# A stencil on VectorE: three products in one wide operation, rows' operands first

**Trace summary.** The page is one execution under the profiler, slowest core; times in us unless marked ns, Lnnn a source line. Parts: engine busy times, 40 slices in busy tenths (PEclk is TensorE's granted clock), DMA queues, the critical chain, the costliest instruction groups (busy, mean ns, idle before and its releaser), DMA issues.

```text
span 419.7 us, 8875 instructions
## 1 busy us (share of the span) xinstructions
PE 382.3 (91%) x2278; PEld 343.3 (82%) x2279; DVE 325.6 (78%) x720; ACT 257.1 (61%) x617; POOL 184.7 (44%) x285
## 2 busy tenths in 40 slices
PE   7797795999999899999999999999999999969891
PEld 5786684989988898989898989898998989857660
DVE  0268898898759898979894898989894948794443
ACT  1532564566848595958685595959583855744651
POOL 0103270516346473737370646465643707553442
PEclk9898996999999999999999999999999999998997
DMA  6997594739168675868685659594955713332524
GB/s 209 327 352 198 195 352 90 252 59 284 30 237 138 232 151 207 178 235 140 216 167 169 112 123 267 119 272 101 277 104 226 141 15 44 66 51 34 83 27 100
DMA packets 43726, 69.01 MB, mean 164 GB/s; under 512 B 9266, under 2 KB 35890, under 8 KB 39602
## 3 DMA queue, kind: packets, MB, share of 16 engines
q1 hardware_dynamic: 30194, 55.46, 37.1%
q0 software_dynamic: 12784, 12.32, 25.0%
q10 hardware_dynamic: 720, 0.87, 0.6%
HBM read 64.41 MB, written 4.19 MB: 163 GB/s over the span
## 4 chain that ended last, share of the span: by engine, by line
PE 47%; DVE 17%; ACT 9%; issue 9%; DMA 8%; POOL 7%; SPq 2%; ACTq 1%; POOLq 0%; DVEq 0%
PE o_ps L1030 13%; PE h_ps L1002 10%; PE l2o_ps L1002 4%; DMA x_sb<-in_rows 3%; PE l2h_ps L1002 3%; PE l2h_ps L1080 3%; POOL rstd L407 3%; DMA p_plus<-edges 3%; DVE stats L775 2%; ACT r L543 2%; PE l_ps L1137 2%; PE l_ps L1116 2%; PE l_ps L1138 2%; DVE r L769 2%; PE l_ps L1129 2%
## 5 line engine op out<-in xcount | busy, mean ns | idle before, releaser
L1030 PE MATMUL o_ps<-wo_sb,hT 128*128 128x256 f32 x512 | 117.3, 384 | 2.3 <-DVE f L798 2.3
L1030 PEld LDWEIGHTS o_ps<-wo_sb,hT 128*128 128x128 f32 x512 | 96.2, 192 | 15.0 <-issue 2.5
L543 ACT ACTIVATE r<-r,norm_shift,rstd 128x256 f32<-128x256 f32 x96 | 52.5, 594 | 82.9 <-POOL norm_shift L409 80.7
L404 POOL TENSOR_TENSOR veps<-mv,eps_sb 128x2 f32<-128x2 f32 x34 | 16.0, 471 | 179.1 <-DVE mv L782 178.0
L1002 PE MATMUL h_ps<-xT_hi,wi_lo 128*128 128x256 f32 x256 | 74.2, 290 | 7.6 <-DVE wi_lo L834 3.8
L1002 PE MATMUL h_ps<-xT_lo,wi_hi 128*128 128x256 f32 x256 | 73.0, 285 | 0.0
L1002 PE MATMUL h_ps<-xT_hi,wi_hi 128*128 128x256 f32 x256 | 72.9, 285 | 0.0
L574 ACT ACTIVATE hT<-h_ps,wo_sb 128x256 f32<-128x256 f32 x128 | 53.0, 468 | 19.1 <-PE h_ps L1002 12.8
L1002 PEld LDWEIGHTS h_ps<-xT_hi,wi_lo 128*128 128x128 f32 x256 | 49.6, 194 | 9.3 <-issue 7.1
L1002 PEld LDWEIGHTS h_ps<-xT_lo,wi_hi 128*128 128x128 f32 x256 | 49.7, 194 | 0.1
L1002 PEld LDWEIGHTS h_ps<-xT_hi,wi_hi 128*128 128x128 f32 x256 | 49.7, 194 | 0.0
(11 more groups left out here) (131 smaller groups left out, 920.2 us busy)
## 6 DMA issues: line engine op xcount, KB each, us to landing
wo_sb<-in_wo SPq DMA_DIRECT2D x15, 1028.0 KB, 7.3
wi_sb<-in_wi SPq DMA_DIRECT2D x15, 1024.0 KB, 5.1
xT_sb<-in_xT SPq DMA_DIRECT2D x16, 256.0 KB, 2.8
x_sb<-in_x SPq DMA_DIRECT2D x16, 256.0 KB, 6.0
rows_sb<-in_rows SPq DMA_DIRECT2D x16, 256.0 KB, 6.8
x_sb<-in_rows POOLq DMA_DIRECT2D x16, 256.0 KB, 7.8
x<-in_rows POOLq DMA_DIRECT2D x16, 256.0 KB, 6.2
y<-in_rows POOLq DMA_DIRECT2D x15, 256.0 KB, 6.4
```

The lines of the kernel that those rows point to most:

```text
L404: nc.gpsimd.tensor_tensor(veps[k][:], mv[k][:, :, 1], eps_sb[k][:], ALU.add).then_inc(done, 1)
L543: nc.scalar.activation(r[k][:, s], r[k][:, s], ACT.Identity, bias=shift[k][:, s:s + 1], scale=rstd[k][:, s:s + 1]).then_inc(norm_act[k], 1)
L1030: mm = nc.tensor.matmul(o_ps[:, s, :], hT[at.buf][:, it, s * P:(s + 1) * P], wo_sb[at.buf][:, it * H:(it + 1) * H], start=(it == 0), stop= ...
```

**Old kernel.**

| | before |
|---|---|
| time, median of 3 runs | 421.04 us |
| profiled execution, its own time | 421.63 us |
| span of the profiled execution | 419.7 us |
| TensorE matmuls, busy | 382.3 us (91%) |
| VectorE, busy | 325.6 us (78%) |
| ScalarE, busy | 257.1 us (61%) |
| GpSimd, busy | 184.7 us (44%) |
| VectorE product of 128 x 256 float32 (line 820), mean | 422 ns |
| VectorE product of 128 x 512 float32 (line 887), mean | 684 ns |

**Task.**

```python
def _L1_cond_ref(f, A_grid, B_grid, dt):
    ...
    Af = A_grid[None] * f[:, None]
    Bf = B_grid[None] * f[:, None]
    gradv_Af = _grad(Af[:, 0], 1) + _grad(Af[:, 1], 2)
    gradvv_Bf = _grad2(Bf[:, 0], 1) + _grad2(Bf[:, 1], 2) + _grad(_grad(Bf[:, 2], 2), 1) + _grad(_grad(Bf[:, 2], 1), 2)
    df = -gradv_Af + gradvv_Bf * 0.5
    f_new = f + df * dt[:, None, None]
    return jnp.maximum(f_new, 0.0)
...
x = _L0_cond_ref(...)   # expert MLP (256 -> 1024 -> 256), layer norm
x = _L1_cond_ref(x, L1_cond_A_grid, L1_cond_B_grid, condB_dt)
x = _L2_cond_ref(...)   # one of three MLPs, or none, by the token's condition, layer norm
x = _L3_cond_ref(...)   # adapter with an expert matrix, layer norm
```

**Modification.** The stencil's three grids for the rows lie side by side in one tile (`g_rows`), those for the columns in another (`g_columns`), and one operation of 128 x 1536 multiplies each set by the token. The signs are arranged so that one operation of 128 x 1024 adds `dq` to `p_plus` and to `p_minus`. The coefficients of the four columns at each end are multiplied into the grids once, in the start (`g_ends`), so that each token needs one small product and one reduction for each direction. The rows' operands are formed first, then the low part of `x2`, then the columns. The low part of the weights is made in two operations of 128 x 1024 instead of four of 128 x 512, except for the first token. The stencil's VectorE operations for a token go from 19 to 10.

```diff
-PREP_STEPS, PREP_ROWS = 19, 15
+PREP_STEPS, PREP_ROWS = 10, 5
...
+                dve.wait_ge(grid_step, 7)
+                for result, k, factor in ((g_ends[:, 0], 0, g_rows[:, 0]), (g_ends[:, 1], 1, g_columns[:, 0]),
+                                          (v_ends[:], 2, g_columns[:, 1])):
+                    nc.vector.tensor_tensor(result, ends_sb[:, :, k].unsqueeze(1).to_broadcast([P, ST, 2, 4]),
+                                            end_columns(factor), ALU.mult).then_inc(grid_step, 1)
+                dve.wait_ge(grid_step, 10)
+                nc.vector.tensor_tensor(g_ends[:, 1], g_ends[:, 1], v_ends[:], ALU.add).then_inc(grid_step, 1)
...
             def split(at):
...
-                for c in range(CHUNKS):
-                    cols = slice(c * CHUNK, (c + 1) * CHUNK)
-                    dve.wait_ge(split_act, base + c + 2)
+                width = 1 if isinstance(at.n, int) and at.n == 0 else 2
+                for c in range(0, CHUNKS, width):
+                    cols = slice(c * CHUNK, (c + width) * CHUNK)
+                    dve.wait_ge(split_act, base + c + width + 1)
                     nc.vector.tensor_tensor(wi_lo[:, :, cols], wi_sb[:, :, cols], wi_hi[:, :, cols].bitcast(F32),
-                                            ALU.subtract).then_inc(split_step, 1)
+                                            ALU.subtract).then_inc(split_step, width)
...
-            def stencil_products(at):
-                ...
-            def stencil_operands(at):
-                ...
+            def stencil_rows(at):
 
                 base = PREP_STEPS * at.n
                 dve.wait_ge(ln_step[0], LN_STEPS[0] * (at.n + 1))
...
                 wait(dve, l1_mm, at.n)
+                nc.vector.tensor_tensor(q_p[:], g_rows[:], f[:].unsqueeze(1).to_broadcast([P, 3, ST, H]), ALU.mult
+                                        ).then_inc(prep_step, 1)
+                nc.vector.tensor_tensor(end_terms[:, 0], g_ends[:, 0], end_columns(f), ALU.mult).then_inc(prep_step, 1)
                 dve.wait_ge(prep_step, base + 1)
+                nc.vector.tensor_tensor(dq[:, :, 1:H - 1], q_p[:, 0, :, 2:H], q_p[:, 0, :, 0:H - 2], ALU.subtract
                                         ).then_inc(prep_step, 1)
+                dve.wait_ge(prep_step, base + 2)
+                nc.vector.reduce_sum(dq[:, :, 0:H:H - 1], end_terms[:, 0], AXIS_X).then_inc(prep_step, 1)
                 dve.wait_ge(prep_step, base + 4)
+                nc.vector.tensor_tensor(q_p[:, 1:3], q_p[:, 1:3], dq[:].unsqueeze(1).to_broadcast([P, 2, ST, H]), ALU.add
                                         ).then_inc(prep_step, 1)
+
+            def stencil_columns(at):
+
+                base = PREP_STEPS * at.n + PREP_ROWS
+                nc.vector.tensor_tensor(uvw[:], g_columns[:], f[:].unsqueeze(1).to_broadcast([P, 3, ST, H]), ALU.mult
                                         ).then_inc(prep_step, 1)
+                nc.vector.tensor_tensor(end_terms[:, 1], g_ends[:, 1], end_columns(f), ALU.mult).then_inc(prep_step, 1)
+                dve.wait_ge(prep_step, base + 1)
+                nc.vector.tensor_tensor(uvw[:, 2, :, 1:H - 1], uvw[:, 2, :, 1:H - 1], uvw[:, 0, :, 2:H], ALU.add
                                         ).then_inc(prep_step, 1)
+                dve.wait_ge(prep_step, base + 2)
+                nc.vector.reduce_sum(uvw[:, 2, :, 0:H:H - 1], end_terms[:, 1], AXIS_X).then_inc(prep_step, 1)
+                dve.wait_ge(prep_step, base + 3)
+                nc.vector.tensor_tensor(uvw[:, 2, :, 1:H - 1], uvw[:, 2, :, 1:H - 1], uvw[:, 1, :, 0:H - 2], ALU.add
+                                        ).then_inc(prep_step, 1)
...
-                    stencil_products(ln0)
+                    stencil_rows(ln0)
                     if not is_step(j, odd, 3):
                         x2_low(l2)
-                    stencil_operands(ln0)
+                    stencil_columns(ln0)
```

More of the change, by code:

```diff
@@ L94, in stencil_constants @@
         plus[S - 1 - n, S - 1], minus[S - 1 - n, S - 1] = far[n], near[n]
+    minus = -minus
     lo, hi = slice(0, P), slice(P, S)
@@ L98, in stencil_constants @@
     tiles = [plus[lo, lo], plus[hi, hi], minus[lo, lo], minus[hi, hi], np.eye(P, dtype=np.float32)]
-    ends = np.array(near + far + far[::-1] + near[::-1], np.float32)
-    return np.ascontiguousarray(np.stack(tiles, 1)), np.ascontiguousarray(np.broadcast_to(ends, (P, 16)))
+    slope = [-3.0, 4.0, -1.0, 0.0]
+    ends = np.array(slope + near + far + [-v for v in slope[::-1]] + far[::-1] + near[::-1], np.float32)
+    return np.ascontiguousarray(np.stack(tiles, 1)), np.ascontiguousarray(np.broadcast_to(ends, (P, 24)))
 def program(nc, x, xT, indices, dt, wi, wo, rows0, grids, w2, w2_sr, b2a, b2b, rows2, rows, cols2, w3, emb,
@@ L117, in program @@
         const_sb = sb("const_sb", [P, 5, P])
-        ends_sb = sb("ends_sb", [P, 2, 2, 4])
+        ends_sb = sb("ends_sb", [P, 2, 3, 4])
         grid_sb = sb("grid_sb", [P, 5, ST, H])
[L120 to L123, removed]
+        g_rows, g_columns = sb("g_rows", [P, 3, ST, H]), sb("g_columns", [P, 3, ST, H])
+        g_ends, v_ends = sb("g_ends", [P, 2, ST, 2, 4]), sb("v_ends", [P, ST, 2, 4])
         w2_hi, w2_lo = sb("w2_hi", [P, L2_BLOCKS, H], F32R), sb("w2_lo", [P, L2_BLOCKS, H], F32R)
@@ L165, in program @@
         f = sb("f", [P, ST, H])
-        p_plus, p_minus = sb("p_plus", [P, ST, H]), sb("p_minus", [P, ST, H])
+        q_p = sb("q_p", [P, 3, ST, H])
+        p_plus, p_minus = q_p[:, 1], q_p[:, 2]
         edges = sb("edges", [P, 2, H])
[L168 to L173, removed]
+        dq = sb("dq", [P, ST, H])
+        uvw = sb("uvw", [P, 3, ST, H])
+        end_terms = sb("end_terms", [P, 2, ST, 2, 4])
         f_new = sb("f_new", [P, ST, H])
@@ L237, in program, with end_columns @@
         sp_passed, dve_passed, pool_passed = sem("sp_passed"), sem("dve_passed"), sem("pool_passed")
-        INDEX_STEPS, GRID_STEPS, FILLS = 10, 7, 8
+        INDEX_STEPS, GRID_STEPS, FILLS = 10, 13, 8
+        def end_columns(tile):
+            return tile[:].rearrange("p s (a b) -> p s a b", b=4)[:, :, 0:H // 4:H // 4 - 1, :]
         def wait(eng, s, value):
@@ L752, in grid_factors @@
                 nc.vector.tensor_scalar(grid_sb[:, 0:2], grid_sb[:, 0:2], 0.5, None, ALU.mult).then_inc(grid_step, 1)
-                nc.vector.tensor_scalar(gq[:], b2, 0.25, None, ALU.mult).then_inc(grid_step, 1)
-                nc.vector.scalar_tensor_tensor(gc[:], b0, -1.0, b1, ALU.mult, ALU.subtract).then_inc(grid_step, 1)
+                nc.vector.tensor_scalar(g_rows[:, 0], b2, 0.25, None, ALU.mult).then_inc(grid_step, 1)
+                nc.vector.scalar_tensor_tensor(g_columns[:, 2], b0, -1.0, b1, ALU.mult, ALU.subtract).then_inc(grid_step, 1)
@@ L756, in halved_sums @@
             def halved_sums():
                 dve.wait_ge(grid_step, 1)
-                for factor, b, half_a, op in ((gp_plus[:], b0, a0, ALU.subtract), (gp_minus[:], b0, a0, ALU.add),
-                                              (guv[:, 0], b1, a1, ALU.subtract), (guv[:, 1], b1, a1, ALU.add)):
-                    nc.vector.scalar_tensor_tensor(factor, b, 0.5, half_a, ALU.mult, op).then_inc(grid_step, 1)
-                dve.wait_ge(consts_loaded, 32)
+                for factor, b, half, half_a, op in ((g_rows[:, 1], b0, 0.5, a0, ALU.subtract),
+                                                    (g_rows[:, 2], b0, -0.5, a0, ALU.subtract),
+                                                    (g_columns[:, 0], b1, 0.5, a1, ALU.subtract),
+                                                    (g_columns[:, 1], b1, 0.5, a1, ALU.add)):
+                    nc.vector.scalar_tensor_tensor(factor, b, half, half_a, ALU.mult, op).then_inc(grid_step, 1)
@@ L762, in halved_sums @@
+                nc.vector.tensor_tensor(g_ends[:, 1], g_ends[:, 1], v_ends[:], ALU.add).then_inc(grid_step, 1)
+                dve.wait_ge(grid_step, 11)
+                for side, end in enumerate((0, 3)):
+                    nc.vector.tensor_tensor(g_ends[:, 1, :, side, end], g_ends[:, 1, :, side, end],
+                                            g_columns[:, 2, :, side * (H - 1)], ALU.add).then_inc(grid_step, 1)
                 dve.wait_ge(rows_loaded, 48)
@@ L872, in derivative_sum @@
                 wait(dve, relu_act, at.n)
-                nc.vector.tensor_tensor(f_new[:], l1_ps[:], w[:], ALU.add).then_inc(final_step, 1)
+                nc.vector.tensor_tensor(f_new[:], l1_ps[:], uvw[:, 2], ALU.add).then_inc(final_step, 1)
             def euler_step(at):
@@ L889, in stencil_products @@
                 wait(dve, l1_mm, at.n)
-                nc.vector.tensor_tensor(p_plus[:], gp_plus[:], f[:], ALU.mult).then_inc(prep_step, 1)
-                nc.vector.tensor_tensor(p_minus[:], gp_minus[:], f[:], ALU.mult).then_inc(prep_step, 1)
-            def stencil_operands(at):
-                base = PREP_STEPS * at.n
```

(27 more changed lines are left out.)

**After the run.** Run time went up by 1.8%.

The changed kernel takes 428.58 us (median of 4 runs, 428.04 to 429.39) against 421.03 us before beside it: a ratio of 1.0185, 95% interval 1.0162 to 1.0209. It is slower by 7.5 us, although VectorE has less to do. (The two profiled executions, from which all timelines and waits come, took 421.63 and 428.17 us, 6.5 us apart.)

A forecast was written before the change was run, and what follows sets the result against it. Mid-run, nearly full TensorE waits eight times for edge rows, on a path started by GpSimd's small chain; VectorE bounds the start. 421.0 + 5.6 - 1.7 = 424.9 us, called 424.5; 8 in 10 between 418.5 and 428.5.

The forecast's parts named there:

- The direction: The whole kernel's time: slower than before the change, chance 0.56, with 424.5 us predicted.
- the mechanism by which GpSimd's chain gets longer: Mid-run, GpSimd's small layer-norm operations sit out the first wide VectorE operation, then the wide addition; shift 0.7 us later or more.
- The term for the start: In the start, where VectorE is the path: 1.0 us gained up to the low part of x, 0.7 us next stencil.
- The other side: GpSimd's operations slip between short ones after the wide product: shift 0.5 us earlier in eight steps, about 415.5 us; faster 0.32.

**Why the prediction was wrong.**

The forecast was 424.5 us, with 418.5 to 428.5 us as its range; measured were 428.58 us. The direction held, and so did the mechanism by which GpSimd's chain gets longer. The wait through which that reaches TensorE, and so the sum, did not.

**The cause.** The three products in one operation of 128 x 1536 make the kernel slower, by holding up GpSimd. GpSimd's first operation behind the statistics, a 128 x 2 addition, took 0.47 us beside a product of 128 x 512, 1.60 us beside the wide one, and 0.18 us with VectorE idle. Undone alone in the changed kernel (three narrow products, everything else as changed), the kernel took 418.42 us against 421.20 us of the kernel before beside it; done alone in the kernel before, 429.37 us against 421.20 us. The Trainium skill, page "SBUF — State Buffer", section "Who interferes with whom", says that a VectorE instruction with two SBUF inputs contends with a GpSimd instruction that reads SBUF. The section "SBUF: two separate sides" of that page says that whichever of the two starts first gets the shared pair of ports for the whole instruction, and that the other is blocked. For a VectorE operation that starts first the trace agrees: the 0.47 us and the 1.60 us end within 0.06 us of the end of the VectorE operation beside them. For a GpSimd operation that is at work first it agrees for a large one and not for `rstd`, as the last section shows.

**What the forecast had right.** VectorE's shorter work was said not to count, because the edge copies come last in a gapless sequence on ScalarE, which GpSimd's shift starts. It held: in the middle of the run they begin 5.48 us after ScalarE's first normalisation in both kernels (241.36 to 246.84 us before, 243.49 to 248.97 us after), and VectorE's busy time fell by 8.7 us while the kernel grew slower. The shift was said to sit out the wide addition after the wide product had pushed it there, 0.7 us later or more: it does, 0.81 us later.

**The step that failed.** The forecast took the later shift to cost 0.7 us in eight steps, those in which TensorE had waited for the stencil's swapped edge rows: 5.6 us. That was the wrong wait. The shift also starts ScalarE's second-layer normalisation `r`, and TensorE needs `r` for the transpose of x3 (the normalised output of the second layer), which comes earlier in the step and in every step. The wait for `r` there rose from 2 times, 4.4 us, to 13 times, 10.0 us, while the wait for the edge rows shrank from 4.7 to 2.9 us. At one token in the middle of the run TensorE starts this transpose without a wait before (first line) and idles 0.59 us ahead of it after the change (second):

```profile
242.67 0.60 PE L1044 MATMUL l_ps<-const_sb,r 128*128 128x128 f32 x4
```

```profile
244.73 0.65 PE L1044 MATMUL l_ps<-const_sb,r 128*128 128x128 f32 x4 [0.59 <-ACT r L545]
```

There was little slack at that transpose. Before, `r` started 1.31 to 1.59 us ahead of it in 10 of the first 12 tokens; after, it starts 1.24 us ahead in every step from the fifth token to the twelfth, as the transpose follows it at once. So in those 10 tokens the slack was 0.07 to 0.35 us, less than the 0.81 us by which the shift came later. From the first token to the fourteenth the 13 steps lost 0.66 us each, 8.5 us where 5.6 us were forecast, and 0.6 us more went in the end of the run.

**The term for the start** was forecast as a gain of 1.7 us and came out as 2.66 us: the first token's second-layer residual begins at 75.99 us in place of 78.65. In the stretch from the first stencil product to the low part of x the gain was 0.81 us where 1.0 us was forecast; 0.25 us more lay ahead of the first product (36.33 in place of 36.58 us), and the rest came after. The 0.25 us mean little, since that product begins between 35.47 and 37.35 us in the eight profiled executions. Counted from it, the residual begins after 42.07 us before and 39.66 us after. The gain did not come from the wide product: with that product alone in the kernel before it is 41.89 us, and in the changed kernel with three narrow products 40.06 us. Which of the merged end columns and the new order brought it was not separated. The larger gain in the start hid 1.0 us of what the steps lost beyond the forecast.

**The other side.** The way to a faster kernel named in the forecast was that GpSimd's operations slip in among the short ones, so that the shift ends 0.5 us earlier in eight steps. In the changed kernel with three narrow products the shift does come earlier: from the end of the statistics to its end 2.71 us pass, in place of the 3.05 us before, since it falls beside the short reduction ahead of the wide addition, where before it sat out the product for `p_plus`. But the steps are no shorter for it: 13 of them take 291.8 us, where the kernel before takes 291.7 us. The 0.6% by which this kernel is faster (418.42 against 421.20 us) lie in the start: its first token's second-layer residual begins at 75.53 us in place of 78.65, and the two spans differ by about as much (416.5 and 419.7 us). Of these 3.1 us, 1.1 lie ahead of the first product, where single executions differ by that.

**What does not follow.** A shorter chain is not always a faster kernel. With every wide operation in place, but VectorE held until the shift was there, the chain took 1.47 us and the kernel 425.04 us against 422.05 us before. VectorE idled 22.3 us ahead of its products, TensorE's wait for the low part of x2 was 8.8 us (4.0 in the changed kernel, 4.8 before), VectorE reached the low part of the second layer's hidden values (`hB_lo`) without a wait in 7 of 16 tokens, where it had waited in all of them, and 13 steps took 300.9 us, no less than with the change. And narrowing the addition alone, behind the wide product, gave 423.83 us against 422.05 us: the shift still came 0.28 us later than before the change.

**What to carry to other kernels.**

Ahead of merging operations on VectorE, look at which small GpSimd operations run beside them and whether an engine waits for those: each of them may have to sit out a whole VectorE operation, so the length of the operations that they meet counts, not VectorE's sum. Here merging three products saved VectorE about 0.1 us (1.76 in place of 1.90 us) and cost GpSimd's chain 0.7 us (3.78 in place of 3.05 us), in every token with a stencil beside it. The wide addition cost nothing once the shift came ahead of it. Put wide operations where GpSimd has nothing urgent (the columns' wide product, behind the chain, stayed wide in the fastest runs). Count a delay on the chain in every step in which its slack is smaller than the delay, not only where a wait shows already; and expect nothing from a chain that is made shorter than the slack asks for (0.34 us shorter than before gave nothing in 13 steps).

**What the runs showed of the hardware.**

Whether a VectorE operation holds GpSimd up hangs, in these traces, on where it reads its operands. In the kernel after, `f_new<-l_ps,uvw`, which reads one of its operands from PSUM, does not delay the GpSimd operation that starts within it:

```profile
255.44 0.69 DVE L889 TENSOR_TENSOR f_new<-l_ps,uvw 128x512 f32<-128x512 f32 x1
255.45 0.19 POOL L407 TENSOR_TENSOR mean_neg<-mv,minus_one 128x2 f32<-128x2 f32 x1
...
255.60 0.68 POOL L409 TENSOR_TENSOR rstd<-veps,minus_half 128x2 f32<-128x2 f32 x1
...
256.26 0.75 DVE L894 SCALAR_TENSOR_TENSOR f_new<-f_new,dt_sb,f 128x512 f32<-128x512 f32 x1
...
256.36 0.70 POOL L411 TENSOR_TENSOR norm_shift<-mean_neg,rstd 128x2 f32<-128x2 f32 x1
```

`rstd` takes 0.68 us here and 0.71 us with VectorE idle, but 1.15 us (from 241.48 us) where it starts inside the row differences `dq` (241.35 to 242.06 us), which read SBUF alone. `norm_shift`, which starts inside the next operation with its tensors in SBUF, takes 0.70 us in place of 0.20 and ends 0.05 us after it.

Behind the end of `dq` `rstd` still takes 0.57 us, as if it had waited there and only then worked. In this time it does not hold VectorE up: the wide addition starts at 242.18 us, 0.45 us ahead of the end of `rstd`, and takes 1.22 us, as long as at the first token (1.23 us at 38.93 us), where GpSimd does nothing. So here the trace differs from the rule that the Trainium skill gives, cited above: this small GpSimd operation does not keep VectorE out for its whole length. A large one does hold VectorE up. In the start a product of 128 x 16, which takes 0.17 us elsewhere, began 0.26 us after GpSimd's 128 x 1024 subtraction, took 2.34 us and ended 0.03 us behind it:

```profile
53.47 2.57 POOL L446 TENSOR_TENSOR w_lo<-hA,w_hi 128x1024 fp32r<-128x1024 f32 x1 [1.91 <-ACT w_hi L521]
...
53.73 2.34 DVE L904 TENSOR_TENSOR end_terms<-g_ends,f 128x16 f32<-128x16 f32 x1
```
